# A conv and recurrent block: zero matmuls ahead of step 0, small roots on other engines, gathers and last store on two hardware queues, 64-row step matmuls

## The edit

- Ahead of step 0, TensorE gets zero matmuls (`fill`) between the centre, variance and tap matmuls, and its order of work there is another.
- rstd of rows 0 and 1 of the first layer norm: before, ScalarE adds eps and GpSimd raises to -0.5; now ScalarE takes the root (eps as bias) and VectorE the reciprocal.
- Splitting the gate bias in three bf16 parts is spread over ScalarE and VectorE, and the bias matmuls come later.
- The six gathers of conv weights: before two each on the queues of SyncE, ScalarE and GpSimd, now three each on SyncE and ScalarE. `v_sb` is no longer cleared, and its loads wait for nothing.
- A step's matmul for the column tile at q reads only the 64 rows of the block in which q lies, so the off-diagonal zeros are not read.
- The second half of the last store goes out on ScalarE's queue. VectorE leaves out the product h*c behind the last step. In row 1, two projections are at a later place in step 1.

```diff
@@ -223,17 +225,17 @@
         x_halves = x.rearrange("(s b) c h w -> s c b (h w)", s=2)
         out_halves = out.rearrange("(s b) c h w -> s c b (h w)", s=2)
 
-        def gather_weights(eng, s, done):
-
-            nq = -(-(ROW_BLOCKS - s) // KS)
-            for part in range(C_SPLIT):
+        def gather_weights(eng, s, parts):
+
+            nq = ROW_BLOCKS // KS
+            for part in parts:
                 eng.dma_start(
                     w_rows[part * C_PART : (part + 1) * C_PART, :].rearrange("p (k e) -> p k e", e=HASH_BLOCK)[:, s::KS, :],
                     bass.AP(
                         pool_rows, (s * K_STEP + part * C_PART * C_STEP) % POOL * HASH_BLOCK,
                         [[C_STEP * HASH_BLOCK, C_PART], [Q_STEP * HASH_BLOCK, nq], [1, HASH_BLOCK]],
                     ),
-                ).then_inc(done, 16)
+                ).then_inc(weights_in, 16)
 
         def load_x(eng, r0, r1, done):
             for s in range(2):
...
@@ -241,6 +243,18 @@
                     x_sb[s * C : (s + 1) * C, :, r0:r1, :].rearrange("p b h w -> p b (h w)"),
                     x_halves[s, :, :, r0 * WW : r1 * WW],
                 ).then_inc(done, 16)
+
+        def store(eng, cols, rows, s):
+            eng.dma_start(
+                out_halves[s, :, :, cols],
+                out_sb[s * C : (s + 1) * C, :, rows, :].rearrange("p b r w -> p b (r w)"),
+            ).then_inc(out_stored, 16)
+
+        def b_twice(row):
+            return row[:].unsqueeze(2).broadcast_to([1, 3, 2, C])
+
+        def b_pair(row):
+            return b_parts[row : row + 1].rearrange("p g (s c) -> p g s c", s=2)
 
         @block.sync
         def _(sp):
...
@@ -252,32 +266,27 @@
             ).then_inc(pool_copied, 16)
             for n in range(3):
                 sp.dma_start(b_row[0:1, n, :], b[n].rearrange("(a n) -> a n", a=1)).then_inc(gates_in, 16)
-            sp.wait_ge(u_rows_set, 2)
+            sp.wait_ge(u_rows_set, 1)
             for n in range(3):
                 sp.dma_start(u_sb[0:C, n, 0:C], u[n]).then_inc(gates_in, 16)
             sp.wait_ge(pool_copied, 16)
-            gather_weights(sp, 0, weights_in)
-
-            sp.wait_ge(weights_in, 16 * 2 * C_SPLIT)
-            sp.wait_ge(more_weights_in, 16 * C_SPLIT)
+            gather_weights(sp, 0, (0, 1))
+            gather_weights(sp, 1, (0,))
+
+            sp.wait_ge(weights_in, 16 * KS * C_SPLIT)
             load_x(sp, HEAD, HH, x_tail_in)
 
-
-            def store(cols, rows):
-                for s in range(2):
-                    sp.dma_start(
-                        out_halves[s, :, :, cols],
-                        out_sb[s * C : (s + 1) * C, :, rows, :].rearrange("p b r w -> p b (r w)"),
-                    ).then_inc(out_stored, 16)
 
             for i in range(OUT_PAIRS):
                 sp.wait_ge(sum_done, 2 * i + 2)
-                store(slice(2 * i * WW, 2 * (i + 1) * WW), slice(0, 2))
+                for s in range(2):
+                    store(sp, slice(2 * i * WW, 2 * (i + 1) * WW), slice(0, 2), s)
             sp.wait_ge(sum_done, HH - 1)
-            store(slice((HH - 2) * WW, (HH - 1) * WW), slice(0, 1))
+            for s in range(2):
+                store(sp, slice((HH - 2) * WW, (HH - 1) * WW), slice(0, 1), s)
+            sp.wait_ge(last_summed, 1)
             sp.wait_ge(sum_done, HH)
-            sp.wait_ge(last_summed, 1)
-            store(slice((HH - 1) * WW, HH * WW), slice(1, 2))
+            store(sp, slice((HH - 1) * WW, HH * WW), slice(1, 2), 0)
             sp.wait_ge(out_stored, 32 * (OUT_PAIRS + 2))
 
         @block.gpsimd
...
@@ -297,7 +306,7 @@
 
             def rstd_c(k):
 
-                gp.wait_ge(veps1_ready, k + 1)
+                gp.wait_ge(veps1_ready, k - 1)
                 nc.gpsimd.tensor_tensor(rstd1[:, k % 2], var1[:, k % 2], mhalf[:], ALU.pow).then_inc(rstd1_ready, 1)
 
             def rstd_t(k, half):
...
@@ -323,14 +332,9 @@
                 ).then_inc(sum_done, 1)
 
 
-            gp.wait_ge(u_rows_set, 2)
             for n in range(3):
                 gp.dma_start(v_sb[0:C, n, 0:C], v[n]).then_inc(v_in, 16)
-            gp.wait_ge(pool_copied, 16)
-            gather_weights(gp, 1, more_weights_in)
-
-            rstd_c(0)
-            rstd_c(1)
+
             rstd_t(0, 1)
             rstd_c(2)
             rstd_t(1, 0)
...
@@ -390,7 +394,10 @@
 
             def spread_rstd_x(k):
 
-                pe.wait_ge(rstd1_ready, k + 1)
+                if k < 2:
+                    pe.wait_ge(inverse1_ready, k + 1)
+                else:
+                    pe.wait_ge(rstd1_ready, k - 1)
                 pe.wait_ge(xc_copied, k + 1)
                 spread(ln1_bank(k), rstd1[:, k % 2], range(N_TILES)).then_inc(spread1_ready, 1)
...
@@ -495,9 +502,10 @@
                 for gate, ready in ((I, zi_ready), (G, zg_ready), (O, zo_ready)):
                     z = z_of(gate, parity, slice(w * HB, (w + 1) * HB))
                     for q in range(0, P, COL_TILE):
+                        rows = slice(q // C * C, (q // C + 1) * C)
                         last = nc.tensor.matmul(
-                            z[q : q + COL_TILE], v_sb[:, gate, q : q + COL_TILE],
-                            hist[:, slot, :], start=False, stop=True, skip_group_check=True,
+                            z[q : q + COL_TILE], v_sb[rows, gate, q : q + COL_TILE],
+                            hist[rows, slot, :], start=False, stop=True, skip_group_check=True,
                         )
                     last.then_inc(ready, 1)
...
@@ -589,10 +597,6 @@
                             project(1, I, 1)
                         else:
                             fill_free(1)
-                    if w == 1 and r == 1:
-                        pe.wait_ge(o_ready, WW + 2)
-                        project(1, G, 1)
-                        project(1, O, 1)
                     if w == 1 and r > 1:
                         fill_free(1)
                     if w == 2:
...
@@ -607,6 +611,11 @@
                             fill_free(3)
                     if w in taps_at:
                         taps(r + 1, taps_at[w])
+                    if w == 1 and r == 1:
+                        pe.wait_ge(ig_ready, WW + 2)
+                        project(1, G, 1)
+                        pe.wait_ge(o_ready, WW + 2)
+                        project(1, O, 1)
                     if w == 5 and r > 1:
                         fill_free(1)
                     if w == 8:
...
@@ -651,28 +660,33 @@
             pe.wait_ge(mats_ready, 1)
             center_x(0)
             center_x(1)
+            fill(3, i_ps[1], True)
             pe.wait_ge(dve_set, DVE_SETS)
             var_x(0)
             var_x(1)
-
-            pe.wait_ge(weights_in, 16 * 2 * C_SPLIT)
-            pe.wait_ge(more_weights_in, 16 * C_SPLIT)
+            fill(4, i_ps[1], True)
+
             pe.wait_ge(ident_ready, 1)
+            spread_rstd_x(0)
+            pe.wait_ge(weights_in, 16 * KS * C_SPLIT)
             transpose_taps(0)
-            spread_rstd_x(0)
+            spread_rstd_x(1)
             transpose_taps(1)
-            spread_rstd_x(1)
-            first_taps(0, FIRST_TAPS, conv_bank)
-            pe.wait_ge(bias_ready, 3)
+            first_taps(0, FIRST_TAPS[0:3], conv_bank)
+            fill(1, g_ps[1], True)
+            first_taps(0, FIRST_TAPS[3:6], conv_bank)
+            first_taps(1, FIRST_TAPS[0:3], g_ps[1])
+            center_t(0, 0)
+            first_taps(1, FIRST_TAPS[3:4], g_ps[1])
+            fill(1, i_ps[0], True)
+            var_t(0, 0)
+            pe.wait_ge(bias_ready, 2)
+            pe.wait_ge(last_bias_ready, 1)
             for gate in (I, G, O):
                 bias(0, gate)
-            first_taps(1, FIRST_TAPS[0:1], g_ps[1])
-            center_t(0, 0)
-            first_taps(1, FIRST_TAPS[1:2], g_ps[1])
-            var_t(0, 0)
-            first_taps(1, FIRST_TAPS[2:4], g_ps[1])
+            first_taps(1, FIRST_TAPS[4:5], g_ps[1])
             spread_rstd_t(0, 0)
-            first_taps(1, FIRST_TAPS[4:6], g_ps[1])
+            first_taps(1, FIRST_TAPS[5:6], g_ps[1])
             pe.wait_ge(blocks_ready, BLOCKS)
             pe.wait_ge(tn_done, 1)
             for gate in (I, G, O):
...
@@ -692,7 +706,8 @@
             nc.scalar.activation(warm_out[:, 0:1], warm[:], ACT.Sqrt)
             load_x(act, 0, HEAD, x_head_in)
             act.wait_ge(pool_copied, 16)
-            gather_weights(act, 2, weights_in)
+            gather_weights(act, 2, (0, 1))
+            gather_weights(act, 1, (1,))
 
             def square_x(k):
                 act.wait_ge(xc_ready, k + 1)
...
@@ -789,21 +804,34 @@
                     if w == 11:
                         var_eps_t(r + 1, 1)
 
+            def std_x(k):
+                act.wait_ge(var1_ready, k + 1)
+                nc.scalar.activation(
+                    std1[:, k], var1_cols(k), ACT.Sqrt, bias=eps_cols[:, 0:1]
+                ).then_inc(std1_ready, 1)
+
```

(68 more changed lines are left out.)

## The program it belongs to

```python
# x: (32, 64, 16, 16) f32; conv weights are hashed out of a pool of 16384 values, in blocks of 16
x = x + (conv3x3(_ln_c(x), w) + bias) * layer_factor      # _ln_c: over the 64 channels
t = _to_tokens(x)                                         # (32, 256, 64)
xt = _ln_t(t)                                             # over the 64 channels
xi, xg, xo = xt @ U_i + b_i, xt @ U_c + b_c, xt @ U_o + b_o

def step(carry, xs):                                      # 256 steps, one for each pixel
    h, c = carry
    i_t = sigmoid(xi_t + h @ V_i)
    g_t = tanh(xg_t + h @ V_c)
    o_t = sigmoid(xo_t + h @ V_o)
    c_new = h * c + i_t * g_t
    h_new = o_t * tanh(c_new)
    return (h_new, c_new), h_new
out = from_tokens(t + hs)                                 # f is computed by the reference, but not used
```

## The kernel as it stood

| | us |
|---|---|
| time, median of 3 (lowest, highest) | 363.31 (362.81, 364.29) |
| the profiled execution | 365.62 |
| its span | 363.3 |
| TensorE matmul busy | 331.2 (91%) |
| VectorE busy | 183.7 (51%) |
| ScalarE busy | 172.3 (47%) |
| GpSimd busy | 66.8 (18%) |
| chain that ended last: TensorE, ScalarE, VectorE, issue | 39%, 26%, 25%, 8% |

### One profiled run, no edit

One profiled execution on the slowest core, in us unless ns is written; L12 is line 12 of the kernel. 1 busy time (PEld: TensorE's weight loads), 2 busy tenths in 40 slices (PEclk: granted clock), 3 DMA queues, 4 the chain that ended last, 5 costly groups with the idle time before them and its releaser, 6 DMA issues.

```text
span 363.3 us, 18658 instructions
## 1 busy us (share of the span) xinstructions
PE 331.2 (91%) x7870; PEld 255.4 (70%) x7870; DVE 183.7 (51%) x900; ACT 172.3 (47%) x1174; POOL 66.8 (18%) x90
## 2 busy tenths in 40 slices
PE   8999999999999999999999999999999999999884
PEld 6887777677777767777776777677777777766652
DVE  4445545454545545454554545455454545445442
ACT  1254545454444545544454545545454554445442
POOL 5201211211112121211212120121212012201000
PEclk9699999999999999999999999999999999999998
DMA  7620000200002000200002000010002000020101
GB/s 164 135 44 3 4 4 4 32 2 4 5 2 32 5 3 4 32 4 5 2 5 32 3 5 4 13 23 4 2 4 34 2 4 3 5 32 3 18 5 14
DMA packets 25257, 6.34 MB, mean 17 GB/s; under 512 B 22870, under 2 KB 24998, under 8 KB 25174
## 3 DMA queue, kind: packets, MB, share of 16 engines
q1 hardware_dynamic: 22038, 4.49, 7.1%
q10 hardware_dynamic: 2880, 0.57, 0.9%
q0 software_dynamic: 256, 0.10, 0.2%
HBM read 3.07 MB, written 2.82 MB: 16 GB/s over the span
## 4 chain that ended last, share of the span: by engine, by line
PE 39%; ACT 26%; DVE 25%; issue 8%; POOL 1%; ACTq 0%
PE i_ps L498 20%; DVE cell_ps L927 14%; ACT ih L739 11%; DVE hist L936 11%; ACT cell_ps L747 10%; PE conv_ps L439 5%; ACT cell_ps L741 5%; PE conv_ps L507 3%; PE o_ps L384 2%; PE g_ps L482 2%; PE i_ps L384 2%; PE o_ps L461 1%; PE conv_ps L417 1%; PE g_ps L498 1%; PE o_ps L498 1%
## 5 line engine op out<-in xcount | busy, mean ns | idle before, releaser
L927 DVE TENSOR_TENSOR_SCAN cell_ps<-cell_ps,ih 128x32 f32<-128x32 f32 x256 | 59.3, 232 | 94.6 <-ACT cell_ps L741 91.5
L739 ACT ACTIVATE ih<-i_ps 128x16 f32<-128x16 f32 x256 | 47.7, 186 | 117.3 <-PE i_ps L498 117.0
L498 PEld LDWEIGHTS i_ps<-hist,v_sb 128*32 128x32 f32 x2040 | 40.1, 108 | 76.0 <-DVE hist L936 72.3
L439 PE MATMUL conv_ps<-xn,w_taps 128*128 128x128 f32 x540 | 90.5, 293 | 0.3
L498 PE MATMUL i_ps<-hist,v_sb 128*32 128x16 f32 x2040 | 65.1, 193 | 24.3 <-DVE hist L936 16.5
L936 DVE TENSOR_TENSOR hist<-cell_ps,o_sb 128x16 f32<-128x16 f32 x256 | 44.7, 175 | 60.1 <-ACT cell_ps L747 60.1
L439 PEld LDWEIGHTS conv_ps<-xn,w_taps 128*128 128x128 f32 x540 | 69.7, 191 | 3.7 <-issue 0.2
L747 ACT ACTIVATE cell_ps<-cell_ps 128x16 f32<-128x16 f32 x256 | 43.0, 168 | 48.4 <-DVE cell_ps L927 47.9
L498 PE MATMUL g_ps<-hist,v_sb 128*32 128x16 f32 x2040 | 59.8, 183 | 0.0
L498 PE MATMUL o_ps<-hist,v_sb 128*32 128x16 f32 x2040 | 59.8, 183 | 0.0
L307 POOL TENSOR_TENSOR rstd<-var,mhalf 128x2 f32<-128x2 f32 x31 | 22.0, 710 | 159.2 <-ACT var L729 159.2
(11 more groups left out here) (120 smaller groups left out, 319.9 us busy)
## 6 DMA issues: line engine op xcount, KB each, us to landing
out<-out_sb SPq DMA_DIRECT2D x14, 128.0 KB, 3.0
x_sb<-in_x SPq DMA_DIRECT2D x2, 768.0 KB, 7.9
pool_rows<-in_L_conv_shared_weight SPq DMA_DIRECT2D x1, 704.0 KB, 4.6
x_sb<-in_x ACTq DMA_DIRECT2D x2, 256.0 KB, 6.4
out<-out_sb SPq DMA_DIRECT2D x4, 64.0 KB, 2.7
w_rows<-pool_rows SPq DMA_DIRECT2D x2, 24.0 KB, 4.4
w_rows<-pool_rows ACTq DMA_DIRECT2D x2, 24.0 KB, 4.9
w_rows<-pool_rows POOLq DMA_DIRECT2D x2, 24.0 KB, 4.8
```

Of the source, the lines that this page charges most:

```text
L439: last = nc.tensor.matmul(conv_ps.rearrange("p (b w) -> p b w", w=WW)[:, images], w_taps[:, tap, :], xn[:, k + dy, images, dx : dx + WW], ...
L498: last = nc.tensor.matmul(z[q : q + COL_TILE], v_sb[:, gate, q : q + COL_TILE], hist[:, slot, :], start=False, stop=True, skip_group_check ...
L739: nc.scalar.activation(ih[:, :, 0], z_of(I, parity, cols), ACT.Sigmoid)
L927: nc.vector.tensor_tensor_scan(state, zero_g, ih[:].rearrange("p b e -> p (b e)"), 0.0, ALU.mult, ALU.add).then_inc(c_ready, 1)
```

## Expected

The prediction took a serial recurrence of 256 steps, 1.31 us each, to bound the kernel. Start 2.3, end 0.6 and steps 1.3 us summed to 4.2 us less: 359.1 us, range 355.0 to 362.0.

## On the chip

The edit saved 0.67% of the run time.

The changed kernel took 361.74 us (median of five, 361.24 to 361.97). The kernel before, run beside it, took 364.29 (median of five, 362.81 to 365.29). The ratio is 0.9933, 95% interval 0.9907 to 0.9959: 0.7% faster. The executions of before are scattered over 2.5 us and those of the changed kernel over 0.7 us; that is the key to the case. Over all 51 executions of the kernel before that ran beside the experiments its mean is 364.44 us; the mean of the five of the changed kernel is 361.67.

A forecast was written before the change was run, and what follows sets the result against it.

The forecast's parts named there:

- a start 2.3 us shorter: Ahead of step 0: held clock, roots for the power and the moved bias split together save 2.3 us.
- an end 0.6 shorter: Behind the last step: issuing one of two stores on the other queue saves about 0.6 us.
- steps 1.3 shorter: Step matmuls with 64 rows: neighbours on different array halves may overlap, 5 ns a step in the mean, 1.3 us.
- Clock 1.1: Ahead of step 0: zero matmuls keeping the clock high save about 0.8 us on first taps, 0.3 on spreads.
- roots for the power 0.9: Layer norm ahead of step 0: root and reciprocal replace GpSimd's power and the eps add, about 0.9 us less.
- VectorE's bias split 0.3: Ahead of step 0: the bias split leaves most of its place on VectorE, worth 0.3 us.
- The delay of the weights: Loads at the start: three gathers in a row on a queue may bring weights up to 0.7 us later; none charged.
- The price of the other side: Steps: halves writing one PSUM bank in turn cost 15 ns in 255 steps, 3.8 us; 364.5 us, slower at 0.05.

## Review

### Why the prediction was wrong in size and right in direction

The forecast was a start 2.3 us shorter, an end 0.6 shorter, steps 1.3 shorter: 4.2 us off a measured 363.31, so 359.1 us. The kernel took 361.74 and ran 0.7% faster, by about 2.5 us beside the kernel before in the same runs.

**The main cause of the gain.** About half of it on average is TensorE's clock ahead of step 0. Two traced executions of the unchanged kernel show the fall: at about 12.5 us the granted clock drops from 1.00 to 0.50 for nearly 7 us, and they took 365.62 and 365.51 us; a third, traced at full clock, took 362.68. Of 51 executions of that kernel 17 look like the third (median 363.06 us), 20 like the first two (365.5), and 14 lie between, untraced. The zero matmuls in the waits prevent the fall. The changed kernel and the variants with nine zero matmuls kept the clock in 43 of 44 executions (the other had a mean clock of 0.973 and took 367.26 us; its trace was not taken, so where it lost the clock isn't known). With them taken out of the changed kernel four of ten lost it, and took 364.32 us or more against some 361.7. Put alone into the kernel before, they held it in ten of ten. As a sum of means: the kernel before took 364.44 us and the changed one 361.67, 2.8 less. The 34 slower executions of before average 2.0 us above its 17 at full clock, which is 1.4 us of the gain; the other 1.4 is what remains at full clock, 363.07 to 361.67, most of it the shorter steps (1.16). By themselves the zero matmuls give less, as they stand in the way: put alone into the kernel before they brought its mean from 364.46 to 363.63 us, with an interval that still reaches to no change.

What decides in a given execution of the kernel before whether the clock falls stays open: its waits are much the same in both (0.13 and 0.20 us behind the centre in a traced execution that lost the clock, 0.13 and 0.12 in the one that kept it). The changed kernel with the power back on GpSimd has an idle stretch of 0.53 us just ahead of the first spread, by the trace of one of its ten executions, and all ten kept the clock; so the length of the last wait alone doesn't decide it. The Trainium skill says (TensorE: Matmul & The Clock Gate, "What's actually happening") that the gate follows how busy TensorE has been of late; filling the waits and keeping the clock agrees with that.

**The step that failed: the start's 2.3 us, and the base they were taken off.** They were read from a profiled execution that had taken 365.62 us, and they are right against it: its first step matmul started at 23.83 us, that of the changed kernel at 21.54. But they were taken off a median of 363.31, of three executions of 362.81, 364.29 and 363.31, of which at least two by their times had kept the clock and had no fall to give back. The profile's own time stood 2.3 us above that median, and the table showed both. On average the start gave some 1.1 us in place of 2.3: 1.4 of the clock, less the 0.24 us that the changed start costs when the clock holds. Taken off 365.62, the sum would have been 361.4, close to the 361.56 of the profiled execution of the changed kernel; but that closeness is in part luck. The span fell by 3.5 us and not by 4.2, the end's 0.6 us never came, and the difference in the times, 4.06 us, is made up by what lies outside the span.

**The split of the start was wrong too.** Clock 1.1, roots for the power 0.9, VectorE's bias split 0.3: the total fits, the parts do not. The clock alone is worth 2.3 to 2.4 us when it falls: from the end of the centre matmuls to the first step matmul the unchanged kernel needs 13.60 and 13.46 us with the fall and 11.16 without. The forecast took for the full rate the 168 ns a pass of a group of four taps; the twelve first taps at full clock take 1.67 us, 139 ns a pass, so they save 1.2 and not 0.8, and the two spreads ahead of them go from 2.17 to 1.18, 1.0 and not 0.3. The other parts add nothing at full clock: the changed kernel needs 11.40, a loss of 0.24, of which 0.16 are the zero matmuls. In the unchanged kernel at full clock the power on GpSimd (2.05 us for two rows from 11.28) ran beside the first transposes, which occupied TensorE from 11.55 to 12.49, right up to the first spread. The roots gave back only what the new order, with the spread ahead of the transposes, would otherwise have lost: undoing them in the changed kernel cost 0.6 us there. A saving at one link of the chain was counted whole, though TensorE had its transposes to run in that time. The delay of the weights that three gathers in a row might have brought, 0.7 us, charged at nothing, did not come: the issue of x's tail, which waits for the weights, starts at 11.18 us before and 11.20 after. The new places of the bias split and of the gathers, and TensorE's new order of work, were not tested one by one.

**The end was mis-sized.** One issue less on the path, 0.6 us, measured nothing: 4.10 us from the last h to the end before, 4.05 after, 3.9 with the store put back on one queue (361.85 us against 361.74). The bytes of the two halves of 64 KB move within the same 1.4 us whichever queues issue them. Issued at one moment on two queues, one half landed after 2.7 us and the other after 3.4: ScalarE's half was the later one in the changed kernel, and SyncE's where the store alone was moved in the kernel before and ScalarE's issue was ahead by 0.04 us. The Trainium skill puts it so for two transfers to disjoint partition halves (DMA: Bandwidth & Descriptors, "Rules for kernel authors"): "they serialize", as both run over the same DMA engines; the trace agrees with the 0.7 us between the two landings.

**The steps were sized nearly right for the wrong reason.** Forecast 1.3 us from overlap of neighbours on different halves of the array; measured 1.16, and that the sizes meet is luck. No overlap is to be seen: a gate's eight passes still take 0.30 us on the chain. A single matmul of 64 rows is a little shorter, 190 ns in place of 193, and so is a step, by 3 to 4 ns, 0.7 to 0.9 us over 255. With 128 rows put back the kernel took 362.75 us. Another part, 0.3 us, is not the rows at all but two projections moved within image row 1, which took 21.43 us before and 21.15 with 128 rows and the move. The Trainium skill says a single matmul with fewer rows takes the same time and that the gain is in concurrency (TensorE: Matmul & The Clock Gate, "Why this matters for your kernels"); to within 3 ns this trace agrees, and in a chain of 255 steps 3 ns can be measured.

**The price of the other side does not add up.** The forecast named as the strongest way to a slower kernel that two halves writing one PSUM bank in turn cost one more pass a step, and put it at 364.5 us. 363.31 and 3.8 us for one more pass a step are 367.1; the figure given takes 2.6 us off for the start and the end, in a case said to save little at the start. Nothing of it came: the passes cost no more with 64 rows.

### What to carry to other kernels

Before a saving read from one profiled execution is taken off a median, compare that execution's own time with the median; where it stands 2 us above it, the profile shows something that other executions do not have. Executions in groups, with mean granted clocks to match, point to a clock that falls by chance in a stretch with waits; zero matmuls there took the chance away here, at a cost of 0.2 to 0.5 us where they stood in the way. Before counting a faster small operation, look at what the waiting engine would have to do in that time anyway.

### What the runs showed of the hardware

- With the same program and hardly different waits, TensorE's clock fell in two traced executions and not in a third. Of 51 more, 20 have the span and mean clock of the fall, 17 those of the full clock, and 14 lie between. A fall costs 2.3 to 2.4 us here: nearly 7 us at 0.50 in a stretch where TensorE is on the chain.
- With zero matmuls in the other waits, an idle stretch of 0.53 us (in the one execution traced) did not bring the clock down in any of ten.
- Matmuls of 64x32 in place of 128x32 with 16 columns are 3 ns shorter (190 against 193 ns).
- Two stores of 64 KB issued at the same moment on two queues land 0.7 us apart, and the last no sooner than of two issued in turn. It was ScalarE's queue that landed last with both issued at once, and SyncE's with ScalarE's issue 0.04 us ahead.
